# A recurrent layer, attention and a mixture of experts in one kernel: gates over four PSUM banks, earlier casts, and the last two output projections summed in PSUM

## The chip, the core and the metric

One core of a Trainium2 chip runs the whole program. The metric is the device time of one execution in microseconds (us): the median of three runs before the change is 408.59 us, between 408.44 and 409.84.

## What is computed

The input x is 32 sequences of 32 tokens with 256 channels; `cond_2048` gives each sequence one vector of 256.

```python
h = cond_2048                                # GRU over the 32 steps, all 32 sequences at once
r, z = sigmoid(i_r + h_r), sigmoid(i_z + h_z)
n = tanh(i_n + r * h_n)
h = (1 - z) * n + z * h                      # saved at each step
x = x + attention(all h)                     # 32 heads of 64, causal, rotary, then Wo and bo
y = causal_conv(x, w = cond_2048) + b        # over the 32 steps
x = x + top2_of_8_experts(y)                 # silu(y w1) * (y w2), then w3; weights by softmax
```

## The kernel before, in words

Every engine has its own list of instructions, and semaphores written by hand tie them together; nothing is scheduled automatically. Weights outside the recurrence are split into a head and a tail of 16 bits, and a product is three matmuls (`three`, lines 350 to 352).

**Recurrence** (PE `gru_step`, L355; ScalarE `gru_steps`, L630; VectorE L836). The 32 sequences and four blocks of 64 channels fill the 128 partitions, so one float32 product of a gate block is 16 matmuls in four column groups. `ps_o[:, u]` holds candidate and reset sums, `ps_s[:, u]` the update gate, with u the step's parity; bias and input products of step t+1 are made while step t's elementwise part runs. L373 makes 16 products of 128 columns (reset and candidate together), then 16 of 64 (update). Then the chain is: tanh of the reset gate (L634), L841 and L844 on VectorE, the candidate's tanh (L638), `fresh` (L851), `state` (L856), transpose (L860), and the next L373. GpSimd splits each state (L1132, L1134) and, from step 6, the weights. In the second half a chunk of the first projection (`project_chunk`, L377) follows each step.

**Attention**, eight groups of four heads. PE's `group` (L494) runs `attend(g, 0)`, `score(g+1, 0)`, `attend(g, 1)`, `project_o(g)`, `score(g+1, 1)`, `project_qk(g+2, 0)`, `project_v(g+1)`, `project_qk(g+2, 1)`. ScalarE copies head k into block diagonals (`spread_k`, L675), likewise probabilities (`spread_p`, L699), takes the exponent and casts outputs (`head_o`, L687); VectorE does rotation (`rotate`, L875 to L879), softmax (L890 to L908), the outputs' tails (`tail_o`, L923) and adds projected outputs to `x2` (`add_o`, L931). GpSimd adds the rotation's products (L1156) and splits the weights. Groups 0 to 5 run in a loop; the work ahead of it and groups 6 and 7 are written out.

**Convolution and experts.** `turn_residual` puts x, turned by a matmul, into `ps_s` and `ps_o`, from where ScalarE copies it (`take_residual`, L778); `turn_y`, `head_y` (L772) and `tail_y` (L1008) make the experts' input. `experts` (L593) runs `expand(e)` and `contract(e-2)` by turns, over four quarters of the tokens; `contract` writes `ps_o[:, e % 2]`, and VectorE's `combine` (L1092) adds it to the output. `find_top` and `choose` on VectorE pick the experts in the first quarter. `keep_clock` is a number of products on zeros, whose results nobody reads.

## Time and profile before

| | before |
|---|---|
| median of three runs | 408.59 us |
| the profiled execution | 409.74 us |
| its span, first to last instruction | 408.0 us |
| TensorE matmuls busy | 376.0 us (92%) |
| VectorE busy | 296.5 us (73%) |
| ScalarE busy | 240.8 us (59%) |
| GpSimd busy | 228.9 us (56%) |
| chain that ended last | TensorE 71%, VectorE 16%, ScalarE 5%, issue 3%, DMA 2% |

The page's chain is followed back from the last instruction, at each step to what released it. Busy time of TensorE counts overlapping matmuls once and says nothing of how full the array is.

### The profile page before, as it was taken

Reading aid. Unit: us, or ns where it says so; the run is one execution under the profiler, and the core shown is the slowest. Engines: PE = TensorE matmul, PEld = TensorE weight load, DVE = VectorE, ACT = ScalarE, POOL = GpSimd, SP = SyncE. Lnnn points to the kernel's source line nnn. Section 1 sums busy time; section 2 is a strip of 40 time slices with the busy share of each in tenths; the row PEclk is TensorE's granted clock in tenths of the full one; section 3 lists DMA queues with packets and bytes.
Section 4 is the critical chain, followed back from the end, with each engine's and each line's share of the span. In section 5 each row is a group of like instructions: output and inputs, shape, how many; then the busy total and the mean of one; then the engine's idle time right before and its main releaser. Section 6 shows DMA issues by size and latency. Waiting matters only on the chain.

```text
span 408.0 us, 14047 instructions
## 1 busy us (share of the span) xinstructions
PE 376.0 (92%) x5664; PEld 271.0 (66%) x5664; DVE 296.5 (73%) x653; ACT 240.8 (59%) x440; POOL 228.9 (56%) x180
## 2 busy tenths in 40 slices
PE   8777788889997999999999999999999898999995
PEld 3555567766656566566666665665666587888884
DVE  2444444556898869869868868788697987888876
ACT  1346666646697568386486586585685844343342
POOL 9435666665877348949849769769789400000000
PEclk9999999999998999999999999999999999999999
DMA  7940000002010100200300201100000000000000
GB/s 262 432 180 0 0 2 1 0 2 104 2 54 2 52 1 0 78 25 0 103 0 11 92 0 51 51 0 26 26 2 2 2 3 2 0 27 22 5 26 26
DMA packets 5974, 17.06 MB, mean 42 GB/s; under 512 B 960, under 2 KB 2368, under 8 KB 5568
## 3 DMA queue, kind: packets, MB, share of 16 engines
q1 hardware_dynamic: 5808, 16.49, 11.5%
q8 instruction: 16, 0.26, 0.3%
q10 hardware_dynamic: 144, 0.26, 0.2%
q14 instruction: 6, 0.05, 0.0%
HBM read 15.70 MB, written 1.05 MB: 41 GB/s over the span
## 4 chain that ended last, share of the span: by engine, by line
PE 71%; DVE 16%; ACT 5%; issue 3%; DMA 2%; POOL 0%; SPq 0%; DVEq 0%; POOLq 0%; ACTq 0%
PE ps_qk L350 10%; PE ps_qk L351 9%; PE ps_qk L352 9%; PE ps_o L475 7%; PE ps_s L457 6%; PE ps_o L373 5%; PE ps_o L350 5%; PE ps_o L352 5%; PE ps_o L351 5%; PE ps_s L350 3%; PE ps_s L352 3%; PE ps_s L351 3%; DVE stateT L860 2%; DMA w_gru<-w_hh_dram 2%; DVE state L856 2%
## 5 line engine op out<-in xcount | busy, mean ns | idle before, releaser
L1156 POOL TENSOR_TENSOR arena<-arena 128x1024 f32<-128x1024 f32 x32 | 75.6, 2365 | 47.4 <-DVE arena L879 47.4
L675 ACT COPY k_bd<-arena 32x1024 f32<-32x1024 f32 x64 | 66.8, 1044 | 3.0 <-POOL arena L1156 2.1
L875 DVE TENSOR_TENSOR arena<-ps_qk,tab 128x1024 f32<-128x1024 f32 x32 | 38.8, 1214 | 26.9 <-PE ps_qk L352 26.9
L699 ACT COPY p_bd<-turned 32x512 f32<-32x512 f32 x62 | 38.2, 616 | 28.5 <-DVE turned L908 27.7
L350 PE MATMUL ps_qk<-hs_hi,w_lo 128*128 128x512 f16 (+2 forms) x184 | 53.2, 315 | 0.9 <-POOL hs_lo L1134 0.9
L351 PE MATMUL ps_qk<-hs_lo,w_hi 128*128 128x512 f16 (+2 forms) x184 | 53.0, 314 | 0.0
L352 PE MATMUL ps_qk<-hs_hi,w_hi 128*128 128x512 f16 (+2 forms) x184 | 53.0, 314 | 0.0
L373 PE MATMUL ps_o<-w_gru,stateT 128*32 128x128 f32 x512 | 20.6, 278 | 17.9 <-DVE stateT L860 17.3
L475 PE MATMUL ps_o<-p_bd,v_s 128*64 128x128 f32 x512 | 33.0, 284 | 4.4 <-DVE o_lo L923 3.6
L350 PE MATMUL ps_s<-o_hi,w_lo 128*128 (+1 forms) x128 | 34.9, 273 | 1.6 <-DVE o_lo L1008 1.4
L475 PEld LDWEIGHTS ps_o<-p_bd,v_s 128*64 128x64 f32 x512 | 29.2, 142 | 9.3 <-issue 5.4
L692 ACT COPY v_s<-ps_o 128x512 f32<-128x512 f32 x32 | 18.7, 583 | 27.6 <-PE ps_o L352 27.4
L350 PE MATMUL ps_o<-w_hi,hs_lo 128*128 128x256 f16 x128 | 34.9, 273 | 0.0
L352 PE MATMUL ps_o<-w_hi,hs_hi 128*128 128x256 f16 x128 | 34.9, 273 | 0.0
L351 PE MATMUL ps_o<-w_lo,hs_hi 128*128 128x256 f16 x128 | 34.9, 273 | 0.0
L352 PE MATMUL ps_s<-o_hi,w_hi 128*128 (+1 forms) x128 | 34.9, 273 | 0.0
L351 PE MATMUL ps_s<-o_lo,w_hi 128*128 (+1 forms) x128 | 34.9, 273 | 0.0
L841 DVE SCALAR_TENSOR_TENSOR cand<-reset,ps_o 128x64 f32<-128x64 f32 x32 | 7.1, 222 | 37.2 <-ACT reset L634 37.2
L1132 POOL CAST hs_hi<-stateT 128x64 f32 (+1 forms) x32 | 15.1, 472 | 30.5 <-DVE stateT L860 30.5
L457 PE MATMUL ps_s<-k_bd,arena 128*32 128x128 f32 x1024 | 31.3, 274 | 0.4 <-ACT k_bd L675 0.4
L457 PEld LDWEIGHTS ps_s<-k_bd,arena 128*32 128x32 f32 x1024 | 27.0, 110 | 5.3 <-issue 4.2
L350 PEld LDWEIGHTS ps_qk<-hs_hi,w_lo 128*128 128x128 f16 x184 | 17.3, 97 | 16.7 <-issue 2.1
(137 smaller groups left out, 979.1 us busy)
## 6 DMA issues: line engine op xcount, KB each, us to landing
raw_qk<-w_qk_dram SPq DMA_DIRECT2D x6, 512.0 KB, 3.3
arena<-w_first_dram SPq DMA_DIRECT2D x1, 2520.0 KB, 15.2
arena<-w_first_dram SPq DMA_DIRECT2D x1, 2100.0 KB, 19.9
raw_v<-w_v_dram SPq DMA_DIRECT2D x7, 256.0 KB, 2.6
raw_o<-w_o_dram SPq DMA_DIRECT2D x7, 256.0 KB, 2.7
w_gru<-w_conv_dram SPq DMA_DIRECT2D x1, 1024.0 KB, 4.8
out_dram<-arena SPq DMA_DIRECT2D x4, 256.0 KB, 2.1
w_gru<-w_ih_dram SPq DMA_DIRECT2D x1, 768.0 KB, 6.0
```

Of the source, the lines that this page charges most:

```text
L350: pe.matmul(ps, a_lo, b_hi, start=first, stop=False)
L351: pe.matmul(ps, a_hi, b_lo, start=False, stop=False)
L352: return pe.matmul(ps, a_hi, b_hi, start=False, stop=last)
L373: mm = pe.matmul(bank[BATCH * c:BATCH * (c + 1), u, cols], stateT[:, 1 - u, k, :], whh[:, k, c, w_cols], start=False, stop=(k == KC - 1), ...
L457: mm = pe.matmul(ps_s[STEPS * b:STEPS * (b + 1), half, tile * P:(tile + 1) * P], q_s[:, part, seq, :], k_bd[:, part, seq, :, :], start=(pa ...
L475: mm = pe.matmul(ps_o[HEAD_DIM * e:HEAD_DIM * (e + 1), hp, tile * P:(tile + 1) * P], v_s[:, half * TILES_H + tile, head * HEAD_DIM:(head + ...
L675: last = nc.scalar.copy(k_bd[rows, :, half * BH:(half + 1) * BH, h, :], k_s[rows, :, half * BH:(half + 1) * BH, :])
L692: nc.scalar.copy(v_s[:, 2 * n:2 * n + 2, :], ps_o[:, n % 2, :]).then_inc(v_ready, 1)
L699: last = nc.scalar.copy(p_bd[part, half, :, STEPS * b:STEPS * (b + 1)], turned[part, half, :, :])
L875: nc.vector.tensor_tensor(into[:, 0].rearrange("p a b t -> p (a b) t"), src.rearrange("p a b t -> p (a b) t"), over(cos, 2 * BH), ALU.mult)
L1132: nc.gpsimd.tensor_copy(hi, stateT[:, u, :, :]).then_inc(hs_hi_saved, 1)
L1156: nc.gpsimd.tensor_tensor(into, both[:, 0], both[:, 1], ALU.add).then_inc(qk_rotated, 1)
```

## The change

- **Start.** The initial state, the first steps of x and the bias are loaded on ScalarE's queue, which leaves SyncE's queue to the two recurrent weights; the rest of x is issued once they have landed. Products on zeros: 18 in place of 24. The bias is split in one VectorE and two ScalarE instructions in place of three on VectorE.
- **Recurrence.** Reset gate in `ps_s[:, 0]`, update gate in `ps_s[:, 1]`, candidate in `ps_o[:, u]`: reset and update are no longer double-buffered, so their input products wait for their readers (`reset_ready`, `fresh_ready`). The state products come in three blocks of 16 with 64 columns each, each with its semaphore. The candidate's sum is written to SBUF. `state` waits for one semaphore, not two; `fresh` waits for GpSimd's split of an older state, and ScalarE no longer does. Projection chunk 6 moves from steps 28 and 29 to 29 and 30.
- **First attention group.** ScalarE casts the outputs of `attend(0, 0)` between the second and third copy of probabilities; VectorE takes the softmax of (0, 1) ahead of the rotation (1, 0, 1) and the tails ahead of (1, 1, 1). In the loop the two casts and tails move from its head to its tail: the same sequence.
- **Groups 6 and 7.** `project_o(6)` leaves its sums open and `project_o(7)` adds to them (weights in the columns of `WO_LAST_AT`); the four `add_o(6)` go. The second half of `project_o(6)` comes after `project_v(7)`; `attend(7, 1)` writes `ps_s`. The filter's tail, on GpSimd, moves between the products of (7, 0) and (7, 1), and the filter's copies go to VectorE and GpSimd.
- **Convolution and experts.** `take_residual` comes ahead of `head_y`; `turn_y(1, 0)` and `tail_y(1, 0)` come sooner. `contract` goes over four banks. The routing products come after `expand(1)`, and the choice is cut into parts between the hidden layers. The last quarter is stored tile by tile.

```diff
...
+WO_LAST_AT = QK1_AT
...
-X_FIRST = 2 * A_SPLIT + 2
-WARM = 24
+X_FIRST = 4
+WARM = 18
...
+        def sums(e):
+            return ps_o[:, e % 4, :] if e % 4 < 2 else ps_qk[:, e % 4, :]
+        def attended_in(g, half):
+            return ps_s if isinstance(g, int) and (g, half) == (GROUPS - 1, 1) else ps_o
...
-            sp.dma_start(state[:, :], h0).then_inc(h0_loaded, 16)
-            sp.dma_start(xT[:, :, 0:X_FIRST, :], x_t[:, :, 0:X_FIRST, :]).then_inc(x_first_loaded, 16)
             sp.dma_start(wih, w_ih).then_inc(wih_loaded, 16)
             sp.dma_start(whh, w_hh).then_inc(whh_loaded, 16)
+            sp.wait_ge(whh_loaded, 16)
             sp.dma_start(xT[:, :, X_FIRST:STEPS, :], x_t[:, :, X_FIRST:STEPS, :]).then_inc(x_loaded, 16)
...
-            with sp.Fori(0, QUARTERS) as n:
+            with sp.Fori(0, QUARTERS - 1) as n:
-            sp.wait_ge(stored, 16 * QUARTERS)
+            for q in range(QTILES):
+                sp.wait_ge(tile_done, q + 1)
+                sp.dma_start(out[QUARTERS - 1, q], out_f[:, (QUARTERS - 1) * QTILES + q, :]).then_inc(stored, 16)
+            sp.wait_ge(stored, 16 * (QUARTERS - 1 + QTILES))
...
+            def gru_inputs(t, u):
+                pe.wait_ge(reset_ready, t + 1)
+                pe.matmul(gate_r, ones16[:, :], bias16[:, CW:2 * CW], start=True, stop=False, skip_group_check=True)
+                pe.matmul(gate_n(u), ones16[:, :], bias_n, start=True, stop=False, skip_group_check=True)
                 pe.wait_ge(x_ready, t + 1)
...
+                add_input(ps_s[:, 0, :], slice(0, CW), slice(CW, 2 * CW), u)
+                add_input(ps_o[:, u, :], slice(0, CW), slice(0, CW), u)
+            def gru_state(t, u):
+                pe.wait_ge(fresh_ready, t + 1)
+                pe.matmul(gate_z, ones16[:, :], bias16[:, 3 * CW:4 * CW], start=True, stop=False, skip_group_check=True)
+                add_input(ps_s[:, 1, :], slice(0, CW), slice(2 * CW, 3 * CW), u).then_inc(x_projected, 1)
+                pe.wait_ge(whh_loaded, 16)
                 pe.wait_ge(state_ready, t + 1)
+                add_state(ps_s[:, 0, :], slice(0, CW), slice(0, CW), u).then_inc(reset_gates, 1)
+                add_state(ps_o[:, u, :], slice(CW, 2 * CW), slice(CW, 2 * CW), u).then_inc(cand_gates, 1)
+                add_state(ps_s[:, 1, :], slice(0, CW), slice(2 * CW, 3 * CW), u).then_inc(update_gates, 1)
...
-            with pe.Fori(0, A_HALF - 1) as i:
+            with pe.Fori(0, A_HALF - 2) as i:
                 for u in range(2):
-                    gru_step(i * 2 + (STEPS // 2 + u), u)
+                    gru_inputs(i * 2 + (STEPS // 2 + u), u)
                     project_chunk(i, u)
-            for u in range(2):
-                gru_step(STEPS - 2 + u, u)
+                    gru_state(i * 2 + (STEPS // 2 + u), u)
+            for t in range(STEPS - 4, STEPS):
+                gru_inputs(t, t % 2)
+                if STEPS - 3 <= t <= STEPS - 2:
+                    project_chunk(A_HALF - 2, t - (STEPS - 3))
+                gru_state(t, t % 2)
+            pe.wait_ge(reset_ready, STEPS + 1)
             keep_clock(KEEP, ps_s[:, 0, :])
...
+                into, more = isinstance(g, int) and g == GROUPS - 1, isinstance(g, int) and g == GROUPS - 2
...
-                        at = WO_AT + hp * DIM + m * P
+                        at = (WO_LAST_AT if into else WO_AT) + hp * DIM + m * P
...
+                                   hp == 0 and not into, hp == HP - 1 and not more)
...
+            def last_groups(g):
+                attend(g, 0)
+                score(g + 1, 0)
+                attend(g, 1)
+                pe.wait_ge(qk_products, g * 4 + 8)
+                pe.wait_ge(x2_updated, g * 4 + 4)
+                project_o(g, HALF_FIRST[0:2])
+                score(g + 1, 1)
+                pe.wait_ge(v_w_ready, g + 1)
+                project_v(g + 1)
+                project_o(g, HALF_FIRST[2:4])
+                attend(g + 1, 0)
+                attend(g + 1, 1)
+                project_o(g + 1, CHANNELS_FIRST)
...
-                        if not (first and e < 4):
-                            pe.wait_ge(combined, n * EXPERTS + (e - 3))
+                        if not (first and e < 6):
+                            pe.wait_ge(combined, n * EXPERTS + (e - 5))
...
-                    nc.scalar.activation(cand[:, 1, :], ps_o[:, u, 3 * CW:4 * CW], ACT.Tanh, scale=1.0 / STATE_SCALE).then_inc(cand_ready, 1)
-                    act.wait_ge(hs_saved, t + 2)
+                    nc.scalar.activation(cand[:, 1, :], cand[:, 0, :], ACT.Tanh, scale=1.0 / STATE_SCALE).then_inc(cand_ready, 1)
                     act.wait_ge(x_projected, t + 1)
+                    act.wait_ge(hs_saved, 2)
                     nc.scalar.activation(x_now[:, u, :, :], xT[:, :, bass.ds(t + 2, 1), :].rearrange("p k o b -> p k (o b)"),
...
+            def last_groups(g):
+                spread_k(g + 1, 1, early)
+                spread_k(g + 1, 1, late)
+                head_o(g, 2)
+                head_o(g, 3)
+                exponent(g + 1, 0)
+                spread_p(g + 1, 0, range(1))
+                take_v(g + 1, range(1))
+                spread_p(g + 1, 0, range(1, 2))
+                take_v(g + 1, range(1, 2))
+                exponent(g + 1, 1)
+                spread_p(g + 1, 0, range(2, TILE_B))
+                take_v(g + 1, range(2, 4))
+                spread_p(g + 1, 1)
+                for n in range(4):
+                    head_o(g + 1, n)
...
-            spread_k(1, 0, early)
             exponent(0, 1)
-            spread_k(1, 0, late)
-            spread_p(0, 1)
+            spread_k(1, 0, range(PER_GROUP))
+            spread_p(0, 1, range(TILE_B // 2))
+            head_o(0, 0)
+            head_o(0, 1)
+            spread_p(0, 1, range(TILE_B // 2, TILE_B))
...
+            take_residual(0)
+            take_residual(1)
             head_y(0, 0)
             head_y(0, 1)
-            take_residual(0)
             head_y(1, 0)
             head_y(1, 1)
-            take_residual(1)
...
+                    dve.wait_ge(cand_gates, t + 1)
+                    dve.wait_ge(reset_ready, t + 2)
+                    nc.vector.scalar_tensor_tensor(cand[:, 0, :], reset[:, :], 1.0, ps_o[:, u, CW:2 * CW], ALU.add, ALU.mult)\
+                    nc.vector.scalar_tensor_tensor(cand[:, 0, :], cand[:, 0, :], 0.5, ps_o[:, u, 0:CW], ALU.mult, ALU.add)\
+                        .then_inc(cand_summed, 1)
+                    nc.vector.scalar_tensor_tensor(ps_o[:, u, 2 * CW:3 * CW], update, 1.0, state[:, :], ALU.add, ALU.mult)\
+                    dve.wait_ge(hs_saved, t + 1)
+                    nc.vector.scalar_tensor_tensor(fresh[:, :], update, 1.0, cand[:, 1, :], ALU.subtract, ALU.mult)\
+                    dve.wait_ge(fresh_ready, t + 2)
+                    nc.vector.scalar_tensor_tensor(state[:, :], ps_o[:, u, 2 * CW:3 * CW], 0.5, fresh[:, :], ALU.mult, ALU.add)\
...
+            def last_groups(g):
+                softmax_front(g + 1, 0)
+                tail_o(g, 2)
+                tail_o(g, 3)
+                softmax_back(g + 1, 0)
+                softmax_front(g + 1, 1)
+                softmax_back(g + 1, 1)
+                spread_conv()
+                for n in range(4):
+                    tail_o(g + 1, n)
...
             rotate(1, 0, 0)
+            softmax_front(0, 1)
             rotate(1, 0, 1)
-            softmax_front(0, 1)
+            softmax_back(0, 1)
             rotate(1, 1, 0)
-            softmax_back(0, 1)
+            tail_o(0, 0)
+            tail_o(0, 1)
             rotate(1, 1, 1)
...
+            def first_quarter():
+                hidden(0, 0, True)
+                tail_hidden(0, 0)
+                hidden(0, 1, True)
+                tail_hidden(0, 1)
+                find_top()
+                hidden(0, 2, True)
+                find_places()
+                tail_hidden(0, 2)
+                hidden(0, 3, True)
+                share()
+                tail_hidden(0, 3)
+                choose()
+                combine(0, 0, 1, True)
+                hidden(0, 4, True)
+                combine(0, 1, 2, True)
+                tail_hidden(0, 4)
+                hidden(0, 5, True)
+                combine(0, 2, 3, True)
...
+            dve.wait_ge(contracted, TOTAL)
+            dve.wait_ge(combined, TOTAL - 1)
+            for q in range(QTILES):
+                tile = (QUARTERS - 1) * QTILES + q
+                nc.vector.scalar_tensor_tensor(out_f[:, tile, :], sums(EXPERTS - 1)[:, q * DIM:(q + 1) * DIM],
+                                               pick[:, tile, 2, EXPERTS - 1:EXPERTS], out_f[:, tile, :],
+                                               ALU.mult, ALU.add).then_inc(tile_done, 1)
...
+                    nc.gpsimd.tensor_copy(conv_w[:, :, :, 0], conv_raw).then_inc(conv_w_headed, 1)
+                products(g + 2, 0)
+                if last:
+                    pool.wait_ge(conv_w_headed, 1)
+                    nc.gpsimd.tensor_tensor(conv_w[:, :, :, 1], conv_raw, conv_w[:, :, :, 0], ALU.subtract).then_inc(conv_w_split, 1)
+                products(g + 2, 1)
                 if not last:
                     split_qk(g + 3, order + 3)
+            def last_weights(g, order):
+                pool.wait_ge(v_loaded, g * 16 + 16)
+                pool.wait_ge(v_projected, g * 4 + 4)
+                split_weights(raw_v, V_AT, order + 1, v_w_ready)
+                pool.wait_ge(o_loaded, g * 16 + 16)
+                split_weights(raw_o, WO_LAST_AT, order + 2, o_w_ready)
...
```

## Rows read from the trace of the kernel before

**Rows 1.** The page, first line.
```profile
span 408.0 us, 14047 instructions
```

**Rows 2.** Windows: stretch, its length, each engine's busy time (count), granted clock PEclk, DMA.
```profile
127.86:131.27 3.41, 3.18 (x30) 3.18 (x32) 3.30 (x6) 2.64 (x3) 3.25 (x4) 0.50 0.02 5
154.40:182.96 28.56, 28.56 (x314) 18.38 (x313) 23.02 (x34) 19.07 (x27) 21.73 (x13) 1.00 0.11 37
```

**Rows 3.** Waits of TensorE, 97 us to the end: total us, times, longest.
```profile
PE ps_o L475 <- DVE o_lo L923: 3.6, 2, 2.6
...
PE ps_o L475 <- ACT v_s L692: 0.8, 1, 0.8
...
PE ps_s L350 <- DVE arena L1076: 0.3, 1, 0.3
```

**Rows 4.** Timeline: start, us, engine, line. Start of one recurrence step, TensorE and ScalarE.
```profile
17.84 0.64 PE L373 MATMUL ps_o<-w_gru,stateT 128*32 128x128 f32 x16 [0.28 <-DVE stateT L860]
...
18.30 0.41 PE L373 MATMUL ps_s<-w_gru,stateT 128*32 128x64 f32 x16
18.55 0.22 ACT L634 ACTIVATE reset<-ps_o 128x64 f32<-128x64 f32 x1 [1.37 <-PE ps_o L373]
```

**Rows 5.** Timeline of VectorE in the same step.
```profile
18.81 0.22 DVE L841 SCALAR_TENSOR_TENSOR cand<-reset,ps_o 128x64 f32<-128x64 f32 x1 [1.02 <-ACT reset L634]
...
19.58 0.23 DVE L851 SCALAR_TENSOR_TENSOR fresh<-ps_s,cand 128x64 f32<-128x64 f32 x1 [0.15 <-ACT cand L638]
19.91 0.23 DVE L856 SCALAR_TENSOR_TENSOR state<-ps_s,fresh 128x64 f32<-128x64 f32 x1
20.17 0.25 DVE L860 STREAM_TRANSPOSE stateT<-state 128x64 f32<-128x64 f32 x1
```

**Rows 6.** Groups by line, ScalarE, 15:80 us: count, busy us, mean ns.
```profile
L643 ACT ACTIVATE x_now<-xT 128x64 f32 x24 | 6.2, 256 | 0.7 <-issue 0.3
...
L638 ACT ACTIVATE cand<-ps_o 128x64 f32<-128x64 f32 x25 | 5.6, 224 | 8.3 <-DVE ps_o L844 8.3
```

**Rows 7.** Timeline, step 28: first projection product and its weights, held by hs_lo.
```profile
85.04 0.10 PEld L350 LDWEIGHTS ps_qk<-hs_hi,w_lo 128*128 128x128 f16 x1 [0.67 <-issue]
85.05 0.20 PE L350 MATMUL ps_qk<-hs_hi,w_lo 128*128 x1 [0.51 <-POOL hs_lo L1134]
```

**Rows 8.** Timeline of the start: products on zeros, w_hh's issue, first state products.
```profile
1.20 7.21 PE L393 MATMUL ps_qk<-warm 128*128 128x512 f16 x24 [1.20 <-DVE warm L817]
...
2.50 0.43 SPq L308 DMA_DIRECT2D w_gru<-w_hh_dram  x1
...
9.94 0.64 PE L373 MATMUL ps_o<-w_gru,stateT 128*32 128x128 f32 x16 [0.62 <-DMA w_gru<-w_hh_dram]
```

**Rows 9.** Timeline of the first attention group: rotation, softmax's front, probability copies, attend.
```profile
115.02 1.21 DVE L875 TENSOR_TENSOR arena<-ps_qk,tab 128x1024 f32<-128x1024 f32 x1
...
117.35 0.69 DVE L890 TENSOR_TENSOR ps_s<-ps_s,tab 128x512 f32<-128x512 f32 x1
...
124.21 2.50 ACT L699 COPY p_bd<-turned 32x512 f32<-32x512 f32 x4 [1.78 <-DVE turned L908]
...
128.09 3.50 PE L475 MATMUL ps_o<-p_bd,v_s 128*64 128x128 f32 x32 [2.58 <-DVE o_lo L923]
```

**Rows 10.** Chain of waits, end of the attention: start, us, what.
```profile
302.94 0.32 PE ps_qk L350
...
308.22 1.89 PE ps_s L457 x64
```

**Rows 11.** Timeline: GpSimd's filter tail, residual copy, first expert product, last transfer.
```profile
305.47 4.57 POOL L1187 TENSOR_TENSOR xT<-w_gru,xT 128x2048 f16<-128x2048 f32 x1
...
334.26 1.00 ACT L778 COPY arena<-ps_s 128x1024 f32<-128x1024 f32 x1
...
338.44 0.27 PE L350 MATMUL ps_s<-o_hi,w_lo 128*128 128x256 f16 x1 [1.35 <-DVE o_lo L1008]
...
405.42 0.38 SPq L341 DMA_DIRECT2D out_dram<-arena  x1
```

307 lines of the change are left out of this document (132 added, 175 removed).

## The prediction

> **What bounds the kernel now.** First the page: a span of 408.0 us [rows 1]. The profiled execution took 409.74 us, 1.7 above its span and 1.15 above the median, so the sum is made on the span and the median moves with it: 408.59 stands for 408.0. Then the windows, the waits and the timelines, which divide the span in three. Up to about 95 us the chain through the recurrence sets the time: in one step PE waits for the transpose, ScalarE for PE, VectorE for ScalarE [rows 4, 5]. From there on PE does: one turn of the attention's loop is 28.56 us with PE busy for all of it [rows 2], and what PE waits for after 97 us is a few holes [rows 3]. So there are three kinds of gain: a shorter chain in each of 32 steps, an earlier first step, and closed holes. What moves off VectorE or ScalarE inside a full stretch brings nothing.
>
> **Start.** Products on zeros begin at 1.20, 24 of them take 7.21; the first state product is at 9.94 and waited for w_hh, issued at 2.50 [rows 8]. The change issues w_hh behind one DMA in place of three, at about 1.4, and holds the rest of x back until it has landed. With the same 7.4 from issue to use w_hh is there by 8.8, with the queue to itself perhaps by 7.3. On PE, the six products on zeros less are about 6 x 0.21 = 1.3 us of the fast ones: their end moves from 8.4 to 7.0. Then come three bias products and 48 input products: 0.2 + 0.5 + 0.4 (16 products of 64 columns start within 0.25, worked out below), so the first state product is at 8.1. I take 8.2: **-1.75**. Ends: w_hh at 8.8 (-1.1), and -2.2. The rest of x is issued near 7.3 and ScalarE needs it for step 2, at 8.2 + 2 x 2.4 + 0.5 = 13.5; 6 us are enough unless its transfer grows. SyncE's later loads move behind that wait too, by about 4 us; their first reader comes at step 6, near 23.
>
> **One recurrence step.** Before: from step 0 at 9.94 [rows 8] to step 3 at 17.84 [rows 4] is 7.90, so 2.63 us each; the transpose at 20.17 [rows 5] is thus 0.30 before step 4.
> - *Reset gate.* Today tanh starts at 0.71 after PE (18.55 against 17.84), behind 16 products of 128 columns that take 0.64; 16 of 64 columns take 0.41 [rows 4]. The difference is 0.23; I take 0.21, because the first block after a wait also loads its first weights. Tanh then starts at 0.50, and could be done at 0.72.
> - *The new wait for the candidate's products.* They start 0.25 behind the reset's (0.41 less one product's 0.22 is 0.19 between first and last start, and one more spacing), so they end at about 0.66 and are seen at 0.72. VectorE waits for both semaphores. A second semaphore has a price in the trace: `state` starts 0.33 after `fresh`, where the transpose starts 0.26 after `state` [rows 5]. So L841's successor starts at 0.79, not 0.97: **-0.18**.
> - *SBUF for the candidate's sum.* ScalarE needs 256 ns from SBUF (L643) and 224 ns from PSUM (L638) for 128x64 [rows 6]: **+0.03**.
> - *One wait less before `state`*: **-0.07** (0.33 to 0.26).
> Together -0.22: 2.41 us.
>
> Does the rest keep up? The update gate's bias and 16 input products now start only once `fresh` is done, which in the new step is at 1.59 + 0.23 = 1.82. Their time isn't in the trace in that place; from the rows it is 0.05 for the semaphore, 0.12 for the bias, 0.25 for the block: PE is ready at 2.26, and the transposed state is there at 2.41. The cover is 0.15; if it goes, each 0.1 more costs 3 us over the run. In the second half the projection chunk (12 matmuls, about 0.35) stands in front of it: reset and candidate inputs end at 1.5, the chunk at about 1.9, so the block starts up to 0.1 late and the cover is nearly used. ScalarE has its weight split (0.89) between x_now and the next tanh, from 1.8 to 2.7, with tanh due at 2.9; GpSimd's work for two steps (about 4.2 us) must fit in 4.8, and `fresh` now waits for it, but two steps late. I keep 2.41 for the first 16 steps and take 2.43 for the rest: 16 x 0.22 + 16 x 0.20 = **-6.7**. Ends: -4.5 (chunk steps gain 0.06 only) and -7.7.
>
> *A rule against one part.* The rows say that SBUF as the source costs ScalarE 32 ns more than PSUM. The Trainium skill, "VectorE: DVE Perf Modes", section "The TRN2 errata — SBUF-src ops pay a fixed extra latency per instruction", puts a small ScalarE copy from SBUF at 350 cycles against 149 by specification. By that gap, some 0.14 us a step as an estimate from the page, the run would be 3.5 us longer than in my sum. By that rule the trace agrees in sign and has a quarter of the size.
>
> *Chunk 6.* At step 28 PE stood 0.51 us for hs_lo [rows 7], with the next step's input products queued behind it. One step later the split is long done. Between 0 and 0.51 I take what is left once the step's free time is used: **-0.3**.
>
> **First attention group.** PE stands 2.6 us before `attend(0, 1)`: probabilities turned at 124.2, four copies to 126.7, then two casts and a tail, start at 128.09 [rows 3, 9]. It then runs 3.50 us for what takes 1.9 elsewhere, because the granted clock fell to 0.50 (1.2 GHz) from 127.86 to 131.27 [rows 2, 9]: 1.6 us more. In the new order VectorE must take (0, 1)'s softmax first, but its scores are only there at 116.5, while the rotation before it is done at 115.0: VectorE idles 1.5 us, and rotation (1, 0, 1) (2.33, from 115.02 to 117.35) ends at 121.0, not 117.35. PE's second half of `project_qk(1, 1)` needs that bank: it waits from 119.1 to 121.0, a new hole of 1.9. Then probabilities are turned at 123.4, two copies to 124.7, a cast to 125.3, the second cast once attend's second half is done at 125.6, two more copies: 127.45. PE has `attend(0, 0)` and `score(1, 0)` until 127.45 too. `attend(0, 1)` ends at 129.4 in place of 131.6. The tails of (0, 2) and (0, 3) now come after softmax's front: 132.7, where PE wants them at 132.1: 0.6 back. **-1.4** at full clock. Ends: -3, and +0.5 if the clock falls after the new hole.
>
> **Groups 6 and 7.** PE stands 0.8 and 1.0 before its two last `attend`s [rows 3]. The second half of `project_o(6)` (2.65 of the 5.3 between 302.94 and 308.22 [rows 10]) now covers that. What is late next is GpSimd: the filter's tail, 4.57 [rows 11], is put ahead of the products of (7, 1), which come 1.3 later; ScalarE then copies k before the casts and the exponent, and takes v between copies, so that `project_v(7)` stands 0.6. `attend(7, 1)` ends at 319.95 against 321.23, and the project that follows must wait 0.15 for a tail. The four `add_o(6)` (0.6 each) were off PE's path. Channels first lets the convolution begin 1.9 earlier (327.3). But `take_residual`, twice 1.00 [rows 11], waits for the residual turned between the two convolutions and now stands ahead of all `head_y`: casts start 6.4 after the first convolution's start, and expand 10.1 after it, where it was 9.3. So expand comes at 337.4, not 338.44: **-1.05**. Ends: 0 and -2.5.
>
> **Experts.** Splitting the choice and the routing behind `expand(1)` lets hidden(1) go ahead of `find_top`: the stalls of `expand(3)` (0.3 [rows 3]) and one of 0.17 go: **-0.5**. Four banks move waits that aren't on PE's path (VectorE needs 1.6 of 1.97 per expert): 0. **End:** two DMAs of half the size, the second issued at about 405.2 against 405.42 [rows 11]: **-0.3**, ends 0 and -0.6.
>
> **Sum.** -1.75 - 6.7 - 0.3 - 1.4 - 1.05 - 0.5 - 0.3 = -12.0: a span of 396.0 and a median of **396.6 us**.
>
> **Rivals.**
> - *The clock falls.* Two holes, 1.9 in the first group and some 2.2 before the experts (today 1.35 with the clock held [rows 11]). Today's fall came with a hole of 2.6 and cost 1.6. For it: the second is nearer to 2.6. Against: it held through 1.35. One fall 398.2, two 399.8.
> - *PE's input block sets the step.* If the block after `fresh` needs 0.15 more than its cover, a step is 2.5, and the median 396.6 + 32 x 0.08 = 399.2. For it: nearly no cover in the second half. Against: the block's products are the same as today's.
> - *SBUF costs more.* The row for it, x_now's, isn't on the chain; a tanh that reads what VectorE has just written may cost more. The nearest upper bound is a second pass of its 0.22 [rows 6]: 0.19 over my 0.03, and 396.6 + 32 x 0.19 = 402.7. Against: reading from SBUF costs x_now 32 ns in 24 cases. (It is the errata rule above.)
> - *Slower: PE's instruction supply.* A step now has 99 products where it had 66, and the update gate's block stands on the chain. Today holds lie beside the chain; the longest hold by `issue` on its weight loads in the recurrence is 0.67 [rows 7]. One such hold on every step, less the cover, is 0.52 x 32 = 16.6: 413.2. It decides from 0.53 a step (12.0 / 32 and the 0.15). Against it: one hold in the whole first half.
> - *Not what it says*: the semaphores leave the order as it is and only the start and the holes gain: 408.59 - 5.3 = 403.3.
>
> **Chances and range.** The forecast 0.57, one or two falls of the clock 0.2, PE's block 0.1, SBUF 0.03, no shorter step 0.05, slower 0.03, others 0.02. The range takes in the ends of step and start on the good side and the first three rivals: 393.0 to 401.0. About 0.5% can be told from no change here: faster 0.95, same 0.02, slower 0.03.
>
> **What would show it.** Right: tanh 0.50 after the step's first PE row, L841's successor at 0.79, steps 2.41 apart with the transpose as the releaser; first state product near 8.2; chunk 6 with no wait; PE's waits before the three `attend`s (4.4 us today) all but gone, and a new one of 1.9 for VectorE inside `project_qk(1, 1)`; granted clock 1.00 through the first group. Wrong: state products released by PE's own inputs, `fresh` released by GpSimd, a granted clock of 0.50, or w_hh landing past 8.8.

## The result and the profile after

The changed kernel takes **405.71 us** (median of 6 runs, 403.94 to 406.22); the kernel before, on the same chip, 409.63 (408.44 to 410.28). The ratio is 0.9902, with a 95% interval of 0.9875 to 0.9928. Forecast were 396.6 and a range from 393.0 to 401.0: the sign is right, the gain is 3.9 us where 12.0 were forecast, and the time is outside the range. The medians also carry a clock that differs from one execution to the next: the six executions of the changed kernel have a mean granted clock of 0.994 to 0.998, and the two shortest (403.94 and 404.56) are the two at 0.998.

| | before | after |
|---|---|---|
| the profiled execution | 409.74 us | 405.47 us |
| its span | 408.0 us | 403.7 us |
| TensorE matmuls busy | 376.0 us (92%) | 385.3 us (95%) |
| VectorE busy | 296.5 us (73%) | 292.8 us (73%) |
| chain: TensorE, VectorE | 71%, 16% | 75%, 11% |

The page, for [rows 1]:
```profile
span 403.7 us, 16101 instructions
...
PE 385.3 (95%) x6714; PEld 276.3 (68%) x6714; DVE 292.8 (73%) x646; ACT 237.4 (59%) x442; POOL 233.1 (58%) x181
...
PE 75%; DVE 11%; ACT 5%; issue 3%; POOL 3%; DMA 2%; DVEq 0%; ACTq 0%
```

To find the missing time, the same events are looked up in both timelines, and the distance between neighbours compared:

| stretch | forecast | before | after | difference |
|---|---|---|---|---|
| start to first state product | -1.75 | 9.94 | 9.26 | -0.68 |
| from there to the last chunk of the projection | -7.0 | 85.64 | 84.63 | **-1.01** |
| from there to the loop's first `attend` | -1.4 | 58.82 | 57.40 | -1.42 |
| one turn of the loop (six are part of the next line) | 0 | 28.56 | 28.56 | 0 |
| from the first `attend` to `expand(0)` | -1.05 | 184.04 | 182.38 | -1.66 |
| `expand(0)` to PE's last product | -0.5 | 65.52 | 66.56 | **+1.04** |
| from there to the end | -0.3 | 3.94 | 3.40 | -0.54 |
| sum | -12.0 | 407.9 | 403.6 | -4.3 |

Nearly everything lacking is in the recurrence (6.0 of 7.7); the rest is 1.1 at the start and 1.5 in the experts, less what groups 6 and 7 and the end gave over the forecast.

**One step.** The timeline of the changed kernel, all engines, for [rows 4, 5] (start, us, engine, line):
```profile
14.04 0.24 DVE L913 STREAM_TRANSPOSE stateT<-state 128x64 f32<-128x64 f32 x1
14.43 0.43 PE L396 MATMUL ps_s<-w_gru,stateT 128*32 128x64 f32 x16
...
14.92 0.22 ACT L694 ACTIVATE reset<-ps_s 128x64 f32<-128x64 f32 x1 [1.35 <-PE ps_s L396]
...
15.23 0.22 DVE L896 SCALAR_TENSOR_TENSOR cand<-reset,ps_o 128x64 f32<-128x64 f32 x1 [0.95 <-ACT reset L694]
...
15.74 0.26 ACT L698 ACTIVATE cand<-cand 128x64 f32<-128x64 f32 x1 [0.17 <-DVE cand L899]
...
16.10 0.23 DVE L907 SCALAR_TENSOR_TENSOR fresh<-ps_s,cand 128x64 f32<-128x64 f32 x1 [0.25 <-ACT cand L698]
16.36 0.22 DVE L910 SCALAR_TENSOR_TENSOR state<-ps_o,fresh 128x64 f32<-128x64 f32 x1
...
16.62 0.24 DVE L913 STREAM_TRANSPOSE stateT<-state 128x64 f32<-128x64 f32 x1
```
Read link by link. From PE's first product, tanh starts 0.49 later (forecast 0.50) and L896 0.80 later (0.79). `state` is 0.26 after `fresh`, as forecast. But `fresh` starts 0.36 after the candidate's tanh, where the timeline of before has 0.26 (19.32 to 19.58) and the forecast 0.29 with SBUF as the source, and PE starts 0.39 after the transpose, not 0.30. A step is 2.58, not 2.41.

Each of the two late links stands behind a second semaphore, one that has long been reached. `fresh` waits for `hs_saved`, and PE for `whh_loaded`, once in each step:
```python
pe.wait_ge(whh_loaded, 16)
pe.wait_ge(state_ready, t + 1)
```

**Holds that nothing releases.** Timeline of TensorE, last step:
```profile
90.27 0.32 PE L396 MATMUL ps_s<-w_gru,stateT 128*32 128x64 f32 x8
91.11 0.32 PE L396 MATMUL ps_s<-w_gru,stateT 128*32 128x64 f32 x8 [0.52 <-issue]
91.37 1.25 PE L434 MATMUL ps_s<-warm 128*128 128x512 f16 x5
```
PE stops in the middle of a block of 16. By the starts of the transposes four steps are longer than 2.6: 3.02 and 2.66 behind the entry into the second loop, 2.65 in the last step but one and 3.05 in the last. Together they are 1.06 over the plain step, where the kernel before had only 0.27, at chunk 6. The sum differs from one execution to the next: the profiles of x7_prologue, x8_adds and x9_adds, which have this recurrence line for line, show 1.7, 1.05 and 0.9.

**The start.** For [rows 8]:
```profile
7.82 0.26 ACT L686 ACTIVATE state<-state 128x64 f32<-128x64 f32 x1 [1.12 <-DMA state<-h_dram]
7.99 0.40 ACT L689 ACTIVATE x_now<-xT 128x64 f32<-128x64 f32 x2
...
8.29 0.43 PE L389 MATMUL ps_s<-w_gru,x_now 128*32 128x64 f32 x16 [0.41 <-ACT x_now L689]
...
9.26 0.41 PE L396 MATMUL ps_s<-w_gru,stateT 128*32 128x64 f32 x16
```
w_hh is no longer what PE waits for; the small loads are late. In the kernel before, where they were issued ahead of the weights or beside them, the small loads landed within 3.3 us (DMA issues, size, us from issue to landing):
```profile
bias_raw<-gate_bias_dram ACTq DMA_DIRECT2D x1, 256.0 KB, 3.1
xT<-x_t_dram SPq DMA_DIRECT2D x1, 256.0 KB, 3.3
state<-h_dram SPq DMA_DIRECT2D x1, 32.0 KB, 2.7
```

**From the first attention group on.** Waits of TensorE from 97 us on, for [rows 3]:
```profile
PE ps_s L378 <- DVE o_lo L1062: 2.2, 1, 2.2
PE ps_qk L378 <- DVE arena L932: 1.9, 1, 1.9
...
PE ps_qk L378 <- DVE o_lo L971: 0.5, 2, 0.3
```
The new hole of 1.9 is there as forecast. The one of 2.2 stands before `expand(0)`, and behind it the clock falls. Timeline, then windows with the granted clock as the third number from the end (0.62 is a stretch in part at 1.2 GHz, in part at 2.4):
```profile
333.67 0.27 PE L378 MATMUL ps_s<-o_hi,w_lo 128*128 128x256 f16 x1 [2.20 <-DVE o_lo L1062]
```
```profile
333.67:338.11 4.44, 4.44 (x31) 3.28 (x32) 2.08 (x4) 1.51 (x3) 0.00 (x0) 0.62 0.00 0
```
From `expand(0)` to the first contraction are 6.79 us, where the kernel before, at full clock, needed 5.13. That is 1.66 lost, and the 1.04 of the table is this less 0.62 gained by the stalls of the experts.

### The profile page after: what moved, and what is told of

It reads as the page before. It is cut to its first block, busy times and chain, and to the rows that moved or that the text cites. A ratio compares the mean times of both kernels' runs of the same rounds, so it can differ in the third digit from the quotient of the medians.

```text
span 403.7 us, 16101 instructions
## 1 busy us (share of the span) xinstructions
PE 385.3 (95%) x6714; PEld 276.3 (68%) x6714; DVE 292.8 (73%) x646; ACT 237.4 (59%) x442; POOL 233.1 (58%) x181
## 3 DMA queue, kind: packets, MB, share of 16 engines
HBM read 15.57 MB, written 1.05 MB: 41 GB/s over the span
## 4 chain that ended last, share of the span: by engine, by line
PE 75%; DVE 11%; ACT 5%; issue 3%; POOL 3%; DMA 2%; DVEq 0%; ACTq 0%
PE ps_qk L378 10%; PE ps_qk L379 9%; PE ps_qk L380 9%; PE ps_s L503 6%; PE ps_o L519 5%; PE ps_s L389 4%; PE ps_s L396 4%; PE ps_s L378 4%; PE ps_s L379 4%; PE ps_s L380 4%; PE ps_o L380 3%; PE ps_o L379 3%; PE ps_o L378 3%; ACT k_bd L736 2%; PE ps_o L396 2%
## 5 line engine op out<-in xcount | busy, mean ns | idle before, releaser
L760 ACT COPY p_bd<-turned 32x512 f32<-32x512 f32 x64 | 39.4, 616 | 25.7 <-DVE turned L961 24.8
L896 DVE SCALAR_TENSOR_TENSOR cand<-reset,ps_o 128x64 f32<-128x64 f32 x32 | 7.1, 222 | 31.7 <-ACT reset L694 31.7
L396 PE MATMUL ps_s<-w_gru,stateT 128*32 128x64 f32 x1024 | 27.8, 221 | 2.0 <-issue 0.5
L519 PE MATMUL ps_o<-p_bd,v_s 128*64 128x128 f32 x480 | 29.5, 276 | 0.1
L519 PEld LDWEIGHTS ps_o<-p_bd,v_s 128*64 128x64 f32 x480 | 25.9, 137 | 5.0 <-issue 4.0
```

The costliest lines, as they stand in the source:

```text
L396: mm = pe.matmul(bank[BATCH * c:BATCH * (c + 1), cols], stateT[:, 1 - u, k, :], whh[:, k, c, w_cols], start=False, stop=(k == KC - 1), ski ...
L519: mm = pe.matmul(attended_in(g, half)[HEAD_DIM * e:HEAD_DIM * (e + 1), hp, tile * P:(tile + 1) * P], v_s[:, half * TILES_H + tile, head * ...
L760: last = nc.scalar.copy(p_bd[part, half, :, STEPS * b:STEPS * (b + 1)], turned[part, half, :, :])
```

## The experiments

Theory W: a semaphore that has long been reached still costs the instruction behind it, and two such waits on the chain took back two thirds of the shorter step. Rival P: PE's block of update-gate inputs, which now starts only behind `fresh`, sets the step, and the waits are hidden behind it.

**x1_whh** takes PE's wait for the weights out of the loop.
```diff
+            pe.wait_ge(whh_loaded, 16)
             with pe.Fori(0, A_HALF) as i:
...
-                pe.wait_ge(whh_loaded, 16)
                 pe.wait_ge(state_ready, t + 1)
```


> Changed kernel with PE's wait for the recurrent weights (whh_loaded) taken out of every step and put once ahead of the loop; nothing else. Theory W (a second semaphore ahead of an instruction costs about 0.07 to 0.09 us on the chain even when it has long been reached): the state products start 0.30 after the transpose in place of 0.39, a step is 2.49 in place of 2.58, the run 32 x 0.09 = 2.9 us shorter, about 402.8. Rival P (PE's input block after fresh sets the step): the state products still start some 0.6 after the block's first product and a step stays within 0.03 of 2.58, the run within 1 us.

Measured: 403.42 us, ratio 0.9867 (0.9835 to 0.9898). Timeline:
```profile
26.35 0.24 DVE L913 STREAM_TRANSPOSE stateT<-state 128x64 f32<-128x64 f32 x1
26.65 0.43 PE L396 MATMUL ps_s<-w_gru,stateT 128*32 128x64 f32 x16
```
The link is 0.30, not 0.39, and a plain step 2.50, not 2.58.

**x2_hs** moves VectorE's wait for `hs_saved` off the chain: it stands ahead of the product that waits for the update gate, not ahead of `fresh`.
```diff
+                    dve.wait_ge(hs_saved, t + 1)
                     dve.wait_ge(update_ready, t + 1)
...
-                    dve.wait_ge(hs_saved, t + 1)
                     dve.wait_ge(cand_ready, t + 1)
```


> Changed kernel with VectorE's wait for GpSimd's split (hs_saved) moved one instruction up, from ahead of fresh to ahead of kept, which is off the chain; nothing else. Theory W: fresh starts 0.29 after the candidate's tanh in place of 0.36, a step is 2.51, the run 2.2 us shorter, about 403.5. Rival G (fresh is late because GpSimd's split or the data itself is late, or a source in SBUF costs ScalarE more than its row says): fresh stays 0.36 behind, no change of the time.

Measured: 403.72 us, ratio 0.9875 (0.9844 to 0.9905). Timeline:
```profile
28.13 0.26 ACT L698 ACTIVATE cand<-cand 128x64 f32<-128x64 f32 x1 [0.17 <-DVE cand L899]
...
28.42 0.23 DVE L907 SCALAR_TENSOR_TENSOR fresh<-ps_s,cand 128x64 f32<-128x64 f32 x1
```
0.29 in place of 0.36, and a step of 2.51.

**x3_both** does both.

> Changed kernel with both edits. Theory W: the two add up, a step is 2.42 (what the prediction had), the run 5.1 us shorter, about 400.6. Rival P: PE's block then sets the step at 2.48 or more, the run at most 3.3 us shorter.

Measured: 402.73 us, ratio 0.9847 (0.9821 to 0.9874). Timeline of one step:
```profile
26.04 0.25 DVE L913 STREAM_TRANSPOSE stateT<-state 128x64 f32<-128x64 f32 x1
26.34 0.43 PE L396 MATMUL ps_s<-w_gru,stateT 128*32 128x64 f32 x16
...
28.47 0.25 DVE L913 STREAM_TRANSPOSE stateT<-state 128x64 f32<-128x64 f32 x1
```
The step is 2.43 all through the first half, with PE still 0.30 behind the transpose: W holds there, P falls. P is right for a part of the second half, though: every second step with a chunk of the projection takes 2.55 to 2.56, with the chunk's products and then the input block still running when the transposed state is there. The whole run gains less than expected, for two reasons that the trace shows. The clock fell before the experts (6.70 from `expand(0)` to the first contraction; in x1_whh and x2_hs it was 5.13), and the last two steps take 3.19 and 3.11.

**y1_kept** goes the other way round: the kernel before with one wait less.
```diff
-                    dve.wait_ge(kept_ready, t + 1)
                     dve.wait_ge(fresh_ready, t + 1)
```


> The kernel before with one wait less per step: state waits for fresh alone, as in the change (kept is issued ahead of fresh on the same engine). Theory W: state starts 0.26 after fresh in place of 0.33, a step is 2.57 in place of 2.635, the run 2.2 us shorter, about 407.4. If the price of a second wait is hidden elsewhere: no change.

Measured: 405.83 us, ratio 0.9931 (0.9904 to 0.9959). Timeline:
```profile
19.33 0.23 DVE L851 SCALAR_TENSOR_TENSOR fresh<-ps_s,cand 128x64 f32<-128x64 f32 x1 [0.15 <-ACT cand L638]
19.59 0.23 DVE L855 SCALAR_TENSOR_TENSOR state<-ps_s,fresh 128x64 f32<-128x64 f32 x1
```
0.26 in place of 0.33 [rows 5], and a step of 2.56 in place of 2.63; the last chunk is 2.3 sooner. The other 1.5 are the clock: in this profile PE stood just as long before `attend(0, 1)`, but the clock stayed at 1.00 in it, where the profile of before has 0.50 [rows 2, 9]. Timeline of TensorE:
```profile
125.77 1.97 PE L475 MATMUL ps_o<-p_bd,v_s 128*64 128x128 f32 x32 [2.58 <-DVE o_lo L922]
```
In the median (409.52 to 405.83) this one line gives nearly as much as the whole change; but its own share is the 2.3, and the rest may go with a clock that happened to stay up.

**b1_tail** asks what the holds at the end are. In x3_both the last four steps are written out, about 100 matmuls each.
```diff
-            for t in range(STEPS - 4, STEPS):
-                gru_inputs(t, t % 2)
-                if STEPS - 3 <= t <= STEPS - 2:
-                    project_chunk(A_HALF - 2, t - (STEPS - 3))
-                gru_state(t, t % 2)
+            with pe.Fori(0, 2) as i:
+                for u in range(2):
+                    gru_inputs(i * 2 + (STEPS - 4 + u), u)
+                    gru_state(i * 2 + (STEPS - 4 + u), u)
+            for pair in range(2):
+                project_chunk(A_HALF - 2, pair)
...
-KEEP = 11
+KEEP = 7
```


> Edit, on top of x3_both (402.73 us, span 400.4): the last four steps run in a loop of two turns without chunk products; both halves of chunk 6 come after the last state's products, in place of four of the eleven products on zeros there. All is computed. In x3_both the steps from the 30th to the 31st and from the 31st to the 32nd transpose take 3.19 and 3.11 us, against 2.43 for a plain step: PE stands still in the middle of a block and no semaphore releases it. Theory I (PE runs short of instructions in code that is written out, some 100 narrow matmuls a step): the looped steps go back to 2.43, so the last chunk product starts 1.4 us sooner, at 89.3 in place of 90.7; chunk 6 costs nothing, as it stands where zeros stood; span 399.0, median 401.3. Theory E (it is the entry into new code that costs, as at the entry into the second loop, where a step takes 0.4 more): one such hold of 0.4 stays, at the entry to the new loop, gain 1.0, median 401.7. Rival (narrow matmuls come too slowly wherever they stand): both holds stay, median 402.7.

Measured: 399.44 us, ratio 0.9751 (0.9734 to 0.9767). Timeline of VectorE (these are the last three transposes):
```profile
83.27 0.24 DVE L914 STREAM_TRANSPOSE stateT<-state 128x64 f32<-128x64 f32 x1
...
85.69 0.24 DVE L914 STREAM_TRANSPOSE stateT<-state 128x64 f32<-128x64 f32 x1
...
88.12 0.24 DVE L914 STREAM_TRANSPOSE stateT<-state 128x64 f32<-128x64 f32 x1
```
2.42 and 2.43 apart, and no hold at the loop's entry: theory I. The edit also takes chunk 6 out of these steps, but the last of the held steps had no chunk in x3_both, and steps with a chunk in the second loop are not held, so the written-out form is what is left as the cause. The last chunk starts 1.21 sooner than in x3_both. The two profiled spans differ by 2.7 (400.4 and 397.7), and the other 1.5 of it is the clock, which stayed up before the experts in this profile. The hold behind the entry into the second loop stays (a step of 3.11), so the cure is not general.

**b2_clock** (on x3_both) looks at the hole before the experts.
```diff
-KEEP_C = 5
+KEEP_C = 14
...
-            take_residual(0)
-            take_residual(1)
             head_y(0, 0)
             head_y(0, 1)
+            take_residual(0)
+            take_residual(1)
```


> Edit, on top of x3_both: 14 products on zeros ahead of the experts in place of 5, and ScalarE casts the first two convolution outputs ahead of its two copies of the residual. All is computed. In x3_both PE stands still from 328.3 to 330.5, and expand(0) and expand(1) then take 4.35 us at a granted clock below full, 2.78 in x1_whh, where it was full. Theory C (idle PE ahead of the experts lets the clock fall, the residual's copies of 1.0 us each hold the first cast): the 9 more products keep PE busy, the clock stays full: -1.6; expand(0) starts 0.8 sooner behind the casts, as the zeros still end about then: together -1.6 to -2.4, span 398.0 to 398.8, median 400.3 to 401.1. Rival Z (the zeros themselves now end last: 14 take 3.15 us at 0.225 each, to 330.2): the clock's gain is there and the casts' only in part, -1.9. Rival N (the fall comes by chance of the clock, not of the hole): low clock again in the first expand, gain 0.8.

Measured: 400.19 us, ratio 0.9773 (0.9756 to 0.9789); from `expand(0)` to the first contraction 5.13, with the clock at 1.00:
```profile
330.13:335.26 5.13, 5.13 (x86) 4.71 (x84) 2.99 (x13) 2.30 (x5) 0.00 (x0) 1.00 0.02 3
```
`expand(0)` is 0.42 sooner after the last chunk, not 0.8: the 14 products on zeros end last (Z). The mean granted clock is 0.999 or 1.0 in all four executions, where x3_both has 0.993 to 0.997.

**x4_start** asks why the start gained 0.7 and not 1.75.
```diff
-            act.dma_start(xT[:, :, 0:X_FIRST, :], x_t[:, :, 0:X_FIRST, :]).then_inc(x_first_loaded, 16)
...
+            sp.dma_start(xT[:, :, 0:X_FIRST, :], x_t[:, :, 0:X_FIRST, :]).then_inc(x_first_loaded, 16)
             sp.dma_start(wih, w_ih).then_inc(wih_loaded, 16)
```


> Edit, on the changed kernel (405.71 us): the first four steps of x are loaded on SyncE's queue ahead of the two recurrent weights, not as the third load on ScalarE's. All is computed. In the changed kernel w_hh was there by 7.6 us, but ScalarE scaled the initial state at 7.82 and made x_now at 7.99, and PE's input products waited for x_now until 8.29; first state product at 9.26. Theory Q (the small loads are late because their packets share the DMA engines with the weights): x is there by 4, the initial state a little sooner, x_now about 7.1; input products are then done before w_hh, which is issued 0.5 later and seen at about 8.1; first state product at 8.4 to 8.8, so -0.5 to -0.9. Rival (the state's 32 KB, still behind the bias on ScalarE's queue, sets it): state scaled at 7.8 as before, x_now ahead of or right behind it, gain 0.1 to 0.3. Other side: w_hh, 0.5 later, is last and lands as slowly as in the kernel before (6.8 from issue): first product at 9.3, no gain.

Measured: 405.51 us, ratio 0.9906 (0.9875 to 0.9937); first state product at 9.43. DMA issues, size, us from issue to landing, first of the changed kernel, then of this one:
```profile
w_gru<-w_ih_dram SPq DMA_DIRECT2D x1, 768.0 KB, 4.8
w_gru<-w_hh_dram SPq DMA_DIRECT2D x1, 768.0 KB, 6.4
...
bias_raw<-gate_bias_dram ACTq DMA_DIRECT2D x1, 129.0 KB, 5.0
xT<-x_t_dram ACTq DMA_DIRECT2D x1, 128.0 KB, 6.3
state<-h_dram ACTq DMA_DIRECT2D x1, 32.0 KB, 6.6
```
```profile
w_gru<-w_ih_dram SPq DMA_DIRECT2D x1, 768.0 KB, 6.1
w_gru<-w_hh_dram SPq DMA_DIRECT2D x1, 768.0 KB, 7.3
...
bias_raw<-gate_bias_dram ACTq DMA_DIRECT2D x1, 129.0 KB, 2.2
xT<-x_t_dram SPq DMA_DIRECT2D x1, 128.0 KB, 2.6
state<-h_dram ACTq DMA_DIRECT2D x1, 32.0 KB, 2.4
```
Once x is ahead, all three small loads land in 2.2 to 2.6. The weights, issued 0.7 and 0.9 later, land 1.8 to 2.0 later. Q is right about the small loads, and the gain goes to the other side: PE now waits for w_ih until 7.9 and for w_hh until 9.4. Of these two orders neither gives more than the other; a third was not tried.

**x8_adds** and **x9_adds** give back to VectorE what summing two projections in PSUM takes away: four operations at the place of `add_o(6)`. x8_adds (the semaphores of the four are left out here):
```diff
-                softmax_back(g + 1, 0)
+                normalize(g + 1, 0)
...
+                for n in range(4):
+                    part = slice((n % 2) * TH, (n % 2) * TH + TH)
...
+                    nc.vector.tensor_tensor(raw_qk[:, part], raw_qk[:, part], raw_qk[:, part], ALU.subtract)
+                turn_probs(g + 1, 0)
```


> Edit, on the changed kernel: four VectorE operations of 128x512 on a scratch buffer nobody reads later (each about 0.7 us) where the kernel before added the sums of project_o(6): between the normalisation of (7, 0) and the transpose of its probabilities. This gives back the VectorE work that summing two output projections in PSUM takes away, and nothing else; the output is not touched. Theory A (the adds were on the path through group 7, as the chain of the kernel before has it, where attend(7, 0) waits for the transpose): 4 x 0.7 = 2.8, less the 0.4 to 1.0 by which the transposed probabilities are early now: PE is held 1.5 to 2.0 us, median 407.2 to 407.7. Theory R (the new order of products in groups 6 and 7 gives the gain, the adds would be hidden): 0 to 0.5, median 405.7 to 406.2.

Measured: 417.96 us, ratio 1.0190 (1.0160 to 1.0221), far over both. Timeline of GpSimd and of VectorE's third and fourth operation:
```profile
307.39 3.83 POOL L1321 COPY k_bd<-xT 32x4096 f16<-32x4096 f16 x1 [0.17 <-POOL w_lo L1263]
307.81 3.97 DVE L1018 TENSOR_TENSOR raw_qk<-raw_qk 128x512 f32<-128x512 f32 x1
...
311.29 3.95 POOL L1321 COPY k_bd<-xT 32x4096 f16<-32x4096 f16 x1
311.70 4.08 DVE L1018 TENSOR_TENSOR raw_qk<-raw_qk 128x512 f32<-128x512 f32 x1
```
The four take 0.68, 1.64, 3.97 and 4.08, 10.24 in all and not 2.8, so the run doesn't answer its question. x9_adds puts `tensor_copy(raw_qk[:, part], ps_s[:, 0, :])` in their place, one source in PSUM.

> Edit, on the changed kernel (405.71 us): as x8_adds, but the four VectorE operations read a PSUM bank (the scores of (7, 0), already normalised) and write the scratch buffer, so that each should take the 0.67 us that an addition of a projected output takes, not the 2.56 that the same size took in x8_adds with both sources in SBUF. The output is not touched. Theory A (the adds were on the path through group 7): 4 x 0.67 = 2.7 later is the transpose of the probabilities of (7, 0), less the 0.2 to 1.0 that it has to spare: +1.7 to +2.4, median 407.4 to 408.1. Theory R (the new order of products gives the gain, the adds would be hidden): 0 to +0.5, median 405.7 to 406.2.

Measured: 408.96 us, ratio 0.9984 (0.9960 to 1.0008), 3.3 over the changed kernel:
```profile
305.08 2.60 DVE L1018 COPY raw_qk<-ps_s 128x512 f32<-128x512 f32 x4
```
```profile
309.48 0.28 PE L379 MATMUL ps_o<-w_hi,hs_lo 128*128 128x256 f16 x1 [2.58 <-ACT v_s L754]
```
PE stands 2.58 in `project_v(7)`, where the changed kernel has 0.19. From the normalisation to the transpose it takes 3.13 in place of 0.73: the copies hold the transpose back by 2.40, and PE by as much (2.39). Behind that hole the clock falls as well (0.66 from 310 to 315). Theory A, with no slack at all. Summing in PSUM is thus worth 2.4 us or more against adds at their old place; adds at a later place were not tried.

**x7_prologue** puts ScalarE and VectorE back into the old order in the first attention group:
```diff
-            softmax_front(0, 1)
             rotate(1, 0, 1)
-            softmax_back(0, 1)
+            softmax_front(0, 1)
             rotate(1, 1, 0)
-            tail_o(0, 0)
-            tail_o(0, 1)
+            softmax_back(0, 1)
             rotate(1, 1, 1)
+            tail_o(0, 0)
+            tail_o(0, 1)
```


> Edit, on the changed kernel: in the first attention group ScalarE and VectorE go in the order of the kernel before (both casts of attend(0, 0) behind the third copy of probabilities; rotation (1, 0, 1) ahead of the softmax of (0, 1), tails before the last rotation). All is computed. Theory O (that order is the whole of the 1.4 us that the changed kernel is ahead by in this group): the loop's first turn begins 1.4 later, the hole of PE moves from the first half of project_qk(1, 1) back to project_o(0), where it was 3.5: median 407.1. Theory C (what gave the 1.4 is that the clock no longer falls behind a shorter hole): if the clock stays full with the hole back in place, +0.3; if it falls, +1.4 to +1.9. Other side: no change, where another part of the edit (weights earlier there) had moved it.

Measured: 406.60 us, ratio 0.9912 (0.9886 to 0.9937). From the last chunk to the loop's first `attend` it takes 58.69, 1.29 more than the changed kernel. Timeline of TensorE:
```profile
126.96 3.37 PE L519 MATMUL ps_o<-p_bd,v_s 128*64 128x128 f32 x32 [2.58 <-DVE o_lo L971]
```
`attend(0, 1)` takes 3.37 where the changed kernel needs 1.97: that is 1.40, more than the whole difference. The holes are nearly as long in sum in one order as in the other: PE is idle for 3.02 here and for 2.79 in the changed kernel (1.9, and pieces of 0.1 to 0.4). y1_kept shows the other half: it has the old order, and where the clock stayed up the same stretch takes 57.28, which is no longer than the changed kernel's 57.40. What the new order gains, it gains by cutting one hole, behind which the clock fell here and in the profile of before (not in y1_kept), into smaller ones, behind which it fell in none of the ten profiles that have them (C).

**b4_best** is b1_tail with the order of b2_clock and 12 products on zeros.
```diff
-KEEP_C = 5
+KEEP_C = 12
```

> Edit, on top of b1_tail (399.44 us, span 397.7): ScalarE casts the first two convolution outputs ahead of its two copies of the residual, and 12 products on zeros stand ahead of the experts in place of 5. All is computed. In b1_tail zeros begin at 325.9 and expand(0) is at 329.3, at full clock. In b2_clock, with 14 zeros, expand(0) came 3.02 after the first of them, where its last input was seen 2.55 after it. With 12 zeros of 0.216 both are 2.6: expand(0) at 328.5, so -0.8, and the clock cannot fall there: span 396.9, median 398.6. Rival (PE's zeros already end last, as in b2_clock): -0.4, median 399.0. Other side: the copies of the residual, now behind the casts, delay the third cast: 0, median 399.4.

Measured: **398.52 us** (398.23 to 398.87), ratio 0.9716 (0.9696 to 0.9737): the fastest of all, 7.2 below the changed kernel and 11.0 below the one before. `expand(0)` comes 238.94 after the last chunk, in b1_tail 239.79: -0.85, as expected. Of this the hold behind the second loop's entry takes back 0.27 (0.81 in place of 0.54):
```profile
50.42 0.22 PE L389 MATMUL ps_s<-w_gru,x_now 128*32 128x64 f32 x1 [0.81 <-issue]
```

## Why the prediction was wrong, step by step

- **Start, -1.75: wrong.** w_hh did land early, at about 7.6. The step that failed is the silence on the other queue: bias, state and x were taken to be there, while in the kernel before, where they landed within 3.3 us, state and x were issued ahead of the weights. They took 5.0 to 6.6 us beside 1.5 MB. The zeros were mis-sized too: 18 of them end at 7.80, not at 7.0. Measured -0.68.
- **Reset gate, separate candidate block, one wait less: right** to 0.01 each (0.49, 0.80, 0.26).
- **SBUF as the source of the candidate's tanh: right.** 0.26 for it, against 224 ns from PSUM [rows 6]. The estimate of 0.14 a step from the Trainium skill, "VectorE: DVE Perf Modes", section "The TRN2 errata — SBUF-src ops pay a fixed extra latency per instruction", is not seen on this chain. It was also worked out wrongly: the 350 and 149 cycles are measured and specified, both from SBUF, and their gap is 0.17 at the 1.2 GHz that the section gives. The section's table sets 224 cycles from SBUF against 172 from PSUM, beside the same term for the size. That is an estimate of 0.04, and the trace agrees with it.
- **"2.41 us a step": this is the failed step.** The text found the price of a second semaphore (0.07) in `state`, applied it to L896 and to the wait that goes, and not to the two waits that the diff adds elsewhere on the chain: `hs_saved` ahead of `fresh` (the text only asked whether GpSimd is in time for it) and `whh_loaded` in every step of PE. With 0.07 and 0.09 more, 2.41 is 2.57; 2.58 was measured, and without the two waits 2.43. Over 31 steps that is 31 x 0.15 = 4.7 us of the 6.0 lacking here; 1.06 are the holds of the next point, and the rest is 0.01 a step.
- **PE's supply of instructions** was a rival as one hold on every step, at 16.6 us. It came, if it is that, as holds at a few places: 1.06 in the changed kernel's profile, 0.9 to 1.7 in three others with the same recurrence, and about 2 in x3_both. The sum had no term for it. b1_tail shows that the holds at the end come with the written-out steps; the one behind the second loop's entry is measured, its cause not settled. That PE lacks instructions in them is the likeliest reading, but no run shows it directly.
- **PE's input block**: no part of the changed kernel's step, but 0.13 in every second chunk step once the step is 2.43; the text's "cover is nearly used" is borne out.
- **Chunk 6, -0.3: right** (-0.27); the two more written-out steps that it costs are part of the holds.
- **First attention group, -1.4: right in size** (-1.42), with the hole of 1.9 at its place. The text had 1.6 of it from the clock and gave back 0.2 net for the waits. x7_prologue and y1_kept show that the gain is the clock's, and not a shorter wait: at full clock the old order takes 57.28 and the new one 57.40. In part that is luck, as the clock behind the old hole fell in two profiles of three.
- **Groups 6 and 7, -1.05: too small a size** (-1.66). `expand(0)` waits for its casts as forecast, but the text put the gain on the reordering and called the adds "off PE's path"; x9_adds shows that in the new order, at their old place, they are on it, with 2.4. How much of the 1.66 is the adds' and how much the reordering's, no run separates.
- **Experts, -0.5: right** (-0.62), and the clock's rival came true before them, +1.66. Nothing in the runs tells when such a hole lets it fall: behind 2.2 the clock fell in the profiles of the changed kernel, x3_both, x8_adds and x9_adds, and held in x1_whh, x2_hs, b1_tail, x4_start and x7_prologue.
- **End, -0.3:** -0.54, inside its ends.
- **The range** was said to take in the first three rivals, but the third, SBUF at 402.7, lies outside its 401.0. With it in, 405.71 would still be outside.

The sum by what was measured: -0.7 - 1.0 - 1.4 - 1.7 - 0.6 + 1.7 - 0.5 = -4.2, for a span that is 4.3 shorter.

## What to carry to other kernels

Count semaphores on a dependent chain as you count instructions: list every wait that the changed code puts ahead of an instruction of the chain, reached or not, and price each; loads that land once belong ahead of the loop, and a wait for another engine's older work ahead of an instruction that has time to spare. In code that issues narrow matmuls as fast as 16 in 0.25 us, look for holes that nothing releases, and try such code in a loop: here that cured the holds at the end, not the one behind a loop's entry. Before you call a hole closed, ask whether the gain is the wait or the clock behind it: with the old order put back, `attend(0, 1)` took 1.4 us more at a fallen clock, and that was the whole of the gain.

## What was not expected of the hardware

- **A reached semaphore costs 0.07 us on VectorE and 0.09 on TensorE** when it is the second ahead of an instruction that is waited for (x1_whh, x2_hs, y1_kept: 0.39 to 0.30, 0.36 to 0.29, 0.33 to 0.26).
- **Holds that no semaphore releases.** In b4_best PE stands 0.81 in the middle of its input products, one step after entering new code; the profile of the changed kernel counts four packets on the instruction queue between 80 and 95 us, x3_both three, b1_tail two, the kernel before one. The Trainium skill, "Runtime: NRT & Kernel Launch", section "Instruction fetch mechanics", says that each sequencer fetches the next 256 instructions by its own DMA queue, mostly hidden, and that a taken branch out of the two pages at hand breaks this prefetch. By that rule written-out code is the safe form; the trace differs: the written-out steps were held (3.19 and 3.11), and the same steps in a loop, without chunk 6, were not (2.43).
- **Two sources in SBUF beside GpSimd.** In x8_adds VectorE's third and fourth operation began 0.4 us into a GpSimd copy and ended 0.55 us after it, at 3.97 and 4.08 us; the first, which began 0.16 ahead of a GpSimd instruction, took 0.68. GpSimd's copies took 3.83 to 3.95 beside them, 3.59 without. The same kind of operation, L1046, takes 0.67 once GpSimd has finished (timeline of the changed kernel):
```profile
321.41 0.67 DVE L1046 TENSOR_TENSOR hs_lo<-arena,hs_hi 128x512 f16<-128x512 f32 x1
```
  The Trainium skill, "SBUF — State Buffer", section "SBUF: two separate sides", has the port pair that both engines share as an exclusive lock, held for a whole instruction, also for a VectorE operation with two SBUF inputs against a GpSimd operation that reads SBUF. By that rule the trace agrees, and x9_adds, with a source in PSUM, at 0.68 each beside GpSimd's `w_lo` and its first copy (still 3.59), bears it out.
- **A small load beside large ones.** 32 KB took 6.6 us from issue to landing beside the weights (changed kernel), and 2.4 where a small load on SyncE's queue held the weights back by 0.7 (x4_start).
